# Attention with three score banks: sum groups two score steps behind the value groups, add-up and turn of the maxima three steps later

### What is the reference?

```python
x = x + gnn(layernorm(x), adj)
x_n = layernorm(x)
q = (x_n @ Wq + bq).reshape(b, s, H, HD)      # s = 2048, H = 8, HD = 32
k = (x_n @ Wk + bk).reshape(b, s, H, HD)
v = (x_n @ Wv + bv).reshape(b, s, H, HD)
scores = jnp.einsum('bqhd,bkhd->bhqk', q, k) / jnp.sqrt(jnp.float32(HD))
attn = jax.nn.softmax(scores, axis=-1)
o = jnp.einsum('bhqk,bkhd->bqhd', attn, v).reshape(b, s, d) @ Wo + bo
h = layernorm(x_n + o, ln1_g, ln1_b)
# each row's best expert of 8, by h @ gate_W + gate_b; its FFN (W1, b1, gelu, W2, b2), times the gate
```

### What does the change do?

The sum group of the unit before moves from j = 5 to 7 and that of the unit itself from 13 to 15, so that two score steps lie between a value group and a sum group. The turn of the maxima and the add-up move from j = 8 to 11. VectorE's row of maxima and its normalisation move from 7 and 9 to 10 and 12. ScalarE's copy of the sums moves from j = 6 to 8, and its rounding of the weights from j = 7 to 4, three steps earlier. The work itself is the same.

```diff
@@ TensorE
                     if j in (5, 9, 13):
                         values(u, j // KG - 1)
-                    if j == 5 and u:
+                    if j == 7 and u:
                         sums(u - 1, 1)
-                    if j == 13:
+                    if j == 15:
                         sums(u, 0)
-                    if j == 8:
+                    if j == 11:
                         if u + 1 < UNITS:
                             turn_maxima(u + 1)
                         if u:
@@ ScalarE
                     if j == 2 and u:
                         copy_values(u - 1)
-                    if j == 6 and u:
+                    if j == 8 and u:
                         copy_sums(u - 1)
-                    if j == 7:
+                    if j == 4:
                         weights_hi(u)
@@ VectorE
-                    if j == 7 and u + 1 < UNITS:
+                    if j == 10 and u + 1 < UNITS:
                         make_row(u + 1)
-                    if j == 9 and u:
+                    if j == 12 and u:
                         normalise(u - 1)
```

### What did one profiled run look like?

The page is one execution under the profiler, slowest core; times in us unless marked ns, Lnnn a source line. Parts: engine busy times, 40 slices in busy tenths (PEclk is TensorE's granted clock), DMA queues, the critical chain, the costliest instruction groups (busy, mean ns, idle before and its releaser), DMA issues. The chain is left out here.

```text
span 855.7 us, 14801 instructions
## 1 busy us (share of the span) xinstructions
PE 732.0 (86%) x5083; PEld 352.7 (41%) x5083; DVE 579.9 (68%) x1175; ACT 454.0 (53%) x935; POOL 528.5 (62%) x380
## 2 busy tenths in 40 slices
PE   3599859999999999999999999999857836999996
PEld 1377622222222222222222222222125726999885
DVE  5889428877777777777877778777105753656553
ACT  1568511766676676766766666666720104444431
POOL 2268741788787887878878788887935210333332
PEclk9699975999999999999999999999977758999999
DMA  9877341121211212111121111211025226676660
GB/s 331 319 253 240 115 139 38 52 63 33 84 34 41 76 34 76 41 54 63 35 64 52 56 43 54 63 34 56 28 85 189 65 46 242 238 263 253 233 247 15
DMA packets 64697, 95.09 MB, mean 111 GB/s; under 512 B 11884, under 2 KB 51760, under 8 KB 62448
## 3 DMA queue, kind: packets, MB, share of 16 engines
q1 hardware_dynamic: 61680, 86.00, 29.8%
q0 software_dynamic: 2944, 8.14, 3.2%
HBM read 55.24 MB, written 15.61 MB: 83 GB/s over the span
## 5 line engine op out<-in xcount | busy, mean ns | idle before, releaser
L747 DVE TENSOR_REDUCE max_part<-ps_m 128x1 f32<-128x512 f32 x512 | 322.1, 682 | 82.1 <-PE ps_m L623 80.0
L729 ACT ACTIVATE p_ring<-ps_e 128x512 f32<-128x512 f32 x512 | 275.9, 607 | 184.9 <-PE ps_e L683 184.8
L600 POOL TENSOR_TENSOR pair_sum<-p_ring 128x1024 f32<-128x1024 f32 x128 | 298.8, 2355 | 102.5 <-PE ps_d L653 82.9
L623 PE MATMUL ps_m<-k_st,q_st 96*128 96x512 f16 x512 | 202.8, 398 | 25.5 <-DVE max_part L747 17.1
L683 PE MATMUL ps_e<-q_st,k_st 98*128 98x512 f16 x512 | 194.9, 386 | 1.3 <-ACT p_ring L729 1.3
L640 PE MATMUL ps_o<-p_ring,v_all 128*32 128x512 f32 x1024 | 136.8, 607 | 6.5 <-ACT p_ring L729 2.1
L683 PEld LDWEIGHTS ps_e<-q_st,k_st 98*128 98x128 f16 x512 | 49.5, 98 | 165.0 <-ACT p_ring L729 70.2
L623 PEld LDWEIGHTS ps_m<-k_st,q_st 96*128 96x128 f16 x512 | 50.5, 99 | 95.9 <-DVE max_part L747 56.8
L1274 ACT ACTIVATE hid<-ps_h,b_b 128x128 f32<-128x128 f32 x184 | 52.5, 370 | 70.3 <-DVE b_b L1292 49.9
L1187 POOL DMA_INDIRECT out<-out_b,to_row x23 | 25.4, 1105 | 93.2 <-DVE out_b L1316 91.6
L653 PE MATMUL ps_d<-pair_sum,ones_b 128*32 128x512 f32 x512 | 66.7, 592 | 2.3 <-POOL pair_sum L600 2.3
(11 more groups left out here) (186 smaller groups left out, 985.9 us busy)
## 6 DMA issues: line engine op xcount, KB each, us to landing
adj_b<-in_adj SPq DMA_DIRECT2D x16, 1024.0 KB, 8.0
stage<-in_W SPq DMA_DIRECT2D x32, 512.0 KB, 3.9
w1h_b<-w1h SPq DMA_DIRECT2D x23, 512.0 KB
w1l_b<-w1l SPq DMA_DIRECT2D x23, 512.0 KB
k_st<-kh_scratch SPq DMA_DIRECT2D x24, 128.0 KB, 2.5
q_st<-qh_scratch SPq DMA_DIRECT2D x96, 32.0 KB, 2.0
x_all<-in_x SPq DMA_DIRECT2D x4, 512.0 KB, 5.6
kh_scratch<-qk SPq DMA_DIRECT2D x32, 64.0 KB, 2.5
```

The lines of the kernel that those rows point to most:

```text
L600: nc.gpsimd.tensor_tensor(pair_sum[:, g % 2, :, :], tiles[:, 0:2, :], tiles[:, 2:4, :], ALU.add).then_inc(pairs_added, 1)
L623: nc.tensor.matmul(ps_m[n % BANKS][:, :], q_st[0:QW, c, (j // NG) * P:(j // NG + 1) * P], k_st[0:QW, head % 2, (j % NG) * GW:(j % NG + 1) ...
L729: nc.scalar.activation(p_ring[:, n % RING, j % KG, :], ps_e[(NT * u + j) % BANKS][:, :], ACT.Exp, scale=SCALE / MS).then_inc(probs_ready, 1)
L747: nc.vector.tensor_reduce(max_part[:, j:j + 1], ps_m[n % BANKS][:, :], AX.X, ALU.max).then_inc(piece_max, 1)
```

### How fast was the old version?

| | |
|---|---|
| median of 3 runs | 855.88 us (852.6 to 856.15) |
| profiled execution | 857.44 us, span 855.7 us |
| busy, whole span | PE 86%, VectorE 68%, GpSimd 62%, ScalarE 53% |
| 300 to 400 us (attention) | PE 93.84 us, VectorE 77.79 us, ScalarE 67.02 us, GpSimd 81.74 us busy of 100, TensorE clock 1.00 |
| one exponential, one copy out of PSUM, one rounding of weights (ScalarE) | 607, 592, 1069 ns |
| one maximum of a piece, one reciprocal (VectorE) | 682, 934 ns |
| one addition of pairs, one scaling of weights (GpSimd) | 2354, 1042 ns |
| weights for `stage`, from issue to landing | 3.9 us (median) |
| idle time of ScalarE that a score matmul ended, 120 to 660 us | 184.8 us |

### Did it help?

Change in run time: +2.5%.

The changed kernel takes 874.43 us (median of 4, 872.62 to 877.52) against 854.24 us before; the ratio is 1.0248, with a 95% interval of 1.0194 to 1.0302. The time is inside the range given and on the side given, though further out than the likeliest case of 866 us.

The account below looks back on a forecast made before the run. TensorE was taken to set the pace, at 15.19 us per attention unit. A gain of 0.8 us against a loss of 0.9 to 1.3 us was written as 3 to 19 us in total, likeliest 10: 866 us, range 849 to 878.

Parts of the forecast that it names:

- the range given: Whole kernel: the predicted time lies between 849 and 878 us.
- the side given: Whole kernel: slower than before, chance 0.60, against 0.23 for faster and 0.17 for the same.
- the likeliest case: Whole kernel: 10 us lost in total, giving 866 us.
- The delay of the scaling: GpSimd's scaling ends 5.9 to 6.4 us after the unit's first score, so ScalarE stops 1.6 to 2.1 us before rounding.
- the stop reaches TensorE: Score of j = 8: its bank is free at about 8.0 us, where TensorE wants it at 6.7 us.
- the price of a typical unit: TensorE in the attention: ScalarE's stop costs it 0.9 to 1.3 us in each unit.
- two added switches: Two sum groups no longer follow another float32 group; each switch costs about 0.2 us, 0.4 us in all.
- The gain from spreading the groups: TensorE's gaps of about 1.2 us close, less 0.4 us of switches: 0.8 us per unit, some 24 us over 30.
- The way to the other side: Banks absorb ScalarE's stop and the 24 us gain stands, at about 833 us; chance of faster 0.23.

### Why was the prediction right, and which of its sizes were off?

**What made the change slower: ScalarE's stop ahead of the early rounding of the weights.** The change lets ScalarE round a unit's expert weights after the exponential of j = 4 instead of j = 7, while it moves the sum group that lets GpSimd finish its additions and scale those weights from j = 13 to j = 15 of the unit before. In the changed kernel ScalarE waits 1.53 us in a typical unit (53.2 us in all) for the scaled weights, and TensorE loses 0.64 us behind it, ahead of the scores of j = 8 and 9. With the rounding alone moved back to j = 7 the kernel took 847.3 us, 1.1% faster than before; with the rounding left at j = 4 but its weights loaded a unit ahead and scaled 4 us before it asks for them, 846.6 us. Two different ways to take away the one wait give the same unit of 14.85 us, against 15.49 us with it. The spread of the matmul groups is in both of these kernels, so it is not what costs; alone it gains 8.5 us.

**The delay of the scaling: right.** The prediction put its end at 5.9 to 6.4 us after the unit's first score and ScalarE's arrival at 4.3 us, hence a stop of 1.6 to 2.1 us. Measured were 5.95, 4.46 and 1.5 us. The Trainium skill, in "PSUM — Partial Sum Buffer", section "Engine vs sequencer instructions", says that ScalarE's queue is strictly first in, first out. The trace agrees: the scores of j = 5 were issued at 316.19 us, yet their exponential began at 319.85 us, once the wait and the rounding were through.

**That the stop reaches TensorE: right, but the price of a typical unit was too high.** Foreseen were 0.9 to 1.3 us in each unit, as the bank of the score of j = 8 would be free about 8.0 us after the unit's first score (7.6 us for the 0.9 us), where TensorE wants it at 6.7 us. Measured in a typical unit were 7.59 and 7.00 us, and 0.64 us lost with the 0.05 us ahead of j = 9. The bank came at the early end of what was foreseen. TensorE came later, because 6.7 us is its pace in the kernel before (these two scores are its j = 0 and j = 8):

```profile
308.79 0.38 PE L683 MATMUL ps_e<-q_st,k_st 98*128 98x512 f16 x1
...
315.55 0.38 PE L683 MATMUL ps_e<-q_st,k_st 98*128 98x512 f16 x1
```

The 0.24 us between 6.76 and 7.00 us agree with one of the two added switches between half-precision and float32 groups, 0.23 us each (below). The prediction charged this switch against the gain, but left it out of the time at which TensorE wants the bank, so it counted it twice.

**The late landings: a term that the prediction lacked.** Counted from the second turn to the last, 30 units take 470.2 us, and 443.0 us with the rounding moved back: 27.2 us, of which 30 times 0.64 us are 19.2 us. Of the other 8 us, 6.4 us lie in the eight units in which GpSimd waited for the load of the weights (three of them take 18.34, 16.63 and 16.23 us), and 1.2 us in the last unit, in which TensorE has no pieces of scores for the maxima to do meanwhile. In the longest, a load issued at 375.69 us was waited for until 381.08 us, which made ScalarE's stop 2.74 us and TensorE's gap 1.74 us. The prediction knew that this load had moved back, but gave all units one delay. With the rounding moved back to j = 7, seven loads landed late as well, by up to 1.37 us of GpSimd's time, and no unit grew:

```profile
475.01 1.05 POOL L592 TENSOR_SCALAR stage<-stage 128x1024 f32<-128x1024 f32 x1 [1.37 <-DMA stage<-in_W]
```

This unit took 14.84 us. So a late landing costs only where the chain behind it has no slack.

**The gain from spreading the groups: the step that was mis-sized.** The prediction gave it 0.8 us in each unit, 24 us in all. With the stop away the unit is 0.34 us shorter than before, 10 us in all, and the kernel 8.5 us faster. The terms, from the timelines of the kernel before (its lines follow) and of the one with only the rounding moved back:

```profile
304.76 0.38 PE L683 MATMUL ps_e<-q_st,k_st 98*128 98x512 f16 x1
305.73 0.39 PE L623 MATMUL ps_m<-k_st,q_st 96*128 96x512 f16 x1 [0.59 <-DVE max_part L747]
306.05 1.06 PE L640 MATMUL ps_o<-p_ring,v_all 128*32 128x512 f32 x8
...
307.91 0.39 PE L683 MATMUL ps_e<-q_st,k_st 98*128 98x512 f16 x1
...
315.76 0.38 PE L623 MATMUL ps_m<-k_st,q_st 96*128 96x512 f16 x1
...
316.32 0.27 PE L631 MATMUL ps_d<-ident,max_col 128*4 128x128 f32 x1 [0.17 <-ACT od_raw L715]
```

In a run of score matmuls one starts every 0.22 us, so what a start is later than that is lost.

- Removed: 0.75 us ahead of a piece of scores (304.76 to 305.73), which waited for VectorE behind the normalisation, and 0.34 us ahead of the turn (315.76 to 316.32), which waited for the copy of the sums. Together 1.09 us, where 1.2 us were expected.
- Not removed, though it was counted: the value group after j = 5 still starts 0.30 us late in both, for an exponential.
- Added and foreseen, two more switches. A value group and a sum group in one took 1.86 us before (306.05 to 307.91); apart, they take 1.00 us each and 0.09 us of lead, 0.23 us more, twice in a unit.
- Added and missed: the sum group of j = 15 overwrites the bank that the normalisation reads, and the normalisation moved to j = 12, so these sums start 0.28 us later than behind a free bank. The wait is in the code (`o_normed` ahead of the sums) and the prediction did not follow it.

1.09 - 0.46 - 0.28 = 0.35 us, the 0.34 us measured.

**Why the time was still held: luck had a part.** For a typical unit a gain of 0.8 us and a price of 0.9 to 1.3 us were foreseen, 0.3 us more in the middle. Measured were a gain of 0.34 us and a price of 0.64 us, which is 0.30 us more as well: both terms were some 0.46 us too large, and the errors cancelled. That gives 9 us over 30 units, the likeliest case of 10 us. The kernel lost some 20 us (16.0 us between the two profiled runs): the late landings and the last unit, which stood in no term, added another 8 us. The prediction's own terms also give 0.1 to 0.5 us in each unit, 3 to 15 us in all, and not the 15.8 us per unit and 19 us that it wrote; the time lies inside the range only because the range was wider than the sum.

**The way to the other side: refuted.** It held that the banks absorb the stop and that 24 us stay won, at about 833 us. TensorE had a value group and a sum group to do meanwhile, and these hid some 0.9 us of the stop of 1.5 us, and 1.0 us of the stop of 2.74 us, but no more. In the kernel before with only the rounding moved to j = 4, the stop was 0.61 us and in the unit read no score started later for its bank. Even that was not free: it took 863.0 us, ratio 1.0084, since ScalarE's copy of the sums came later and the turn of the maxima stood 0.37 us instead of 0.17 us for it. Nor is the gain of 24 us there without the stop: the two kernels without it gain some 9 us.

### What carries over to other kernels?

When work of one engine is moved earlier, look for the end of what feeds it, and ask whether the same change moves that end later. Here the early rounding alone costs 7 us and the later groups alone gain 8.5 us, but together they met in one wait, and a gain of 1% became a loss of 2.5%. An engine that runs in program order hands a stop to everything behind it, so list every consumer of its next few results (the score banks, but also the copy that a turn waits for), and every reader of a bank that a moved matmul overwrites. If a feeding chain ends in a DMA, leave it slack for the late landings too.

### What did the runs show of the hardware?

Rows from the windows view of the changed kernel, in the unit that took 18.34 us. The columns are the stretch, its length, the busy us of TensorE's matmuls, its weight loads, VectorE, ScalarE and GpSimd (with the number of instructions), the granted clock, the DMA engines' share and GB/s:

```profile
381.00:385.00 4.00, 2.26 (x17) 0.52 (x20) 1.51 (x3) 2.84 (x5) 3.64 (x3) 0.98 0.00 0
385.00:389.00 4.00, 4.00 (x21) 0.72 (x13) 1.38 (x3) 2.33 (x5) 4.00 (x2) 0.59 0.00 0
```

After TensorE had been busy for only 2.26 of 4 us, its granted clock was 0.59 of full speed in the mean of the next 4 us; read in steps of 1 us it was 0.50 from 385 to 388 us, the lower of its two levels (1.2 of 2.4 GHz), and 1.00 again from 389 us on. A score took 0.61 us there instead of 0.39 us. In another unit, whose gap was 1.67 us long, TensorE was busy for 2.33 of 4 us, the clock stayed at 1.00 and the unit took 16.63 us. So the dip went with about 1.7 us on top of the wait itself, but what sets it off was not tested. With the stop away, either way, the clock read 1.00 through all of 300 to 600 us.
